# Where x, its transposes and the identity start within a 512-byte line of a partition

## What was changed

`fill` allocates an unused tile that brings the next tile's start to byte 480 of a 512-byte line. It is called before x and before v. With the starts above, `fill_x` takes 352 bytes and `fill_v` 160, so that x, xT_hi, xT_lo, ident and ident_b go from byte 128 to byte 480 of a line, ones_b from 384 to 224, and the small tiles behind it move by 352 bytes; v, k and the arena move by 512 in all and stay at byte 480. Nothing else differs.

```diff
+LINE, PHASE = 512, 480
...
+        def fill(name):
+
+            at = -(-nc.sbuf_base // 32) * 32
+            if (PHASE - at) % LINE:
+                sbuf(name, [P, (PHASE - at) % LINE // 4], F32)
+
+        fill("fill_x")
         x = sbuf("x", [P, TT, DIM], F32)
         xT = pair("xT", [P, KD, TOK])
         ident = sbuf("ident", [P, P], F32)
...
         r_first = sbuf("r_first", [P, TT], F32)
+        fill("fill_v")
         v = pair("v", [P, NM, HDIM])
         k = pair("k", [P, BATCH * CTX])
```

## The computation

```python
x = x + matmul(fake_quant(layernorm(x)), fake_quant(ctx))      # 8-bit quantised product
x = x + ffn(layernorm(x))        # 1792 rows in 56 blocks of 32: the argmax row of each block
x = x + attention(layernorm(x), ctx)    # 32 query heads, 8 key/value heads, head size 128
x = x + experts(layernorm(x))    # 8 experts of rank 16, the best one per token

# attention, for each key/value head with its 4 query heads
q = query @ Wq + bq
k_, v_ = split(kv @ Wkv + bkv, 2)
attn = softmax(q @ k_.T / sqrt(128))
x = x + (attn @ v_) @ Wo + bo
```

## Where the time went without the edit

| what | value |
|---|---|
| time, median of 3 runs (lowest to highest) | 660.29 us (657.98 to 660.82) |
| profiled execution: its own time, and its span | 661.02 us, 659.2 us |
| mean granted TensorE clock, share of full speed | 0.992 |
| TensorE matmuls (PE): busy | 634.8 us (96%) in 3114 instructions |
| TensorE weight loads (PEld): busy | 512.9 us (78%) |
| VectorE (DVE), ScalarE (ACT), GpSimd (POOL): busy | 424.8, 339.4, 294.4 us |
| chain that ended last: TensorE, issue, VectorE, ScalarE, GpSimd | 65%, 15%, 7%, 6%, 5% |

### Profiler output for the unedited kernel

How to read it: one execution, slowest core, us unless ns; L and a number is a source line. 1 busy time by engine, 2 the same in 40 slices (tenths; PEclk the granted TensorE clock), 3 DMA queues, 4 the chain that set the end, 5 groups by cost and what they waited for, 6 DMA issues and landing times.

```text
span 659.2 us, 9811 instructions
## 1 busy us (share of the span) xinstructions
PE 634.8 (96%) x3114; PEld 512.9 (78%) x3116; DVE 424.8 (64%) x928; ACT 339.4 (51%) x700; POOL 294.4 (45%) x260
## 2 busy tenths in 40 slices
PE   6989999999999979999999999999999999999997
PEld 4767788788878767887887888788788788788774
DVE  5883616677668477378368458548638647737855
ACT  3464423333333377467458448538637737735831
POOL 2430102211216178268358448539628727834800
PEclk9999999999999979999999999999999999999999
DMA  8303001312100210110102011011022012001301
GB/s 303 113 0 128 1 0 65 128 64 95 64 32 1 92 37 1 64 54 11 64 0 64 16 48 64 0 64 64 0 64 64 0 64 64 0 0 34 63 1 65
DMA packets 22220, 33.84 MB, mean 51 GB/s; under 512 B 5824, under 2 KB 6000, under 8 KB 22200
## 3 DMA queue, kind: packets, MB, share of 16 engines
q1 hardware_dynamic: 22192, 33.59, 15.7%
q10 hardware_dynamic: 8, 0.00, 0.0%
HBM read 32.53 MB, written 1.05 MB: 51 GB/s over the span
## 4 chain that ended last, share of the span: by engine, by line
PE 65%; issue 15%; DVE 7%; ACT 6%; POOL 5%; DMA 1%; POOLq 0%; DVEq 0%; ACTq 0%
PE bank L307 18%; PE bank L308 18%; PE bank L309 18%; PE bank L765 6%; POOL prob L452 3%; POOL wq_lo L443 2%; ACT prob L1147 2%; ACT probT_hi L1156 1%; ACT wo_hi L1126 1%; PE bank L578 1%; DVE o_lo L1553 1%; DVE probT_lo L1542 1%; DVE neg_max L1530 1%; DVE stats L1267 1%; POOL x L486 1%
## 5 line engine op out<-in xcount | busy, mean ns | idle before, releaser
L452 POOL TENSOR_TENSOR prob<-prob,exp_inv 128x512 f32<-128x512 f32 x128 | 133.4, 1043 | 95.8 <-DVE exp_inv L1537 95.2
L1147 ACT ACTIVATE prob<-bank,neg_bias 128x512 f32<-128x512 f32 x128 | 88.9, 694 | 70.5 <-DVE neg_bias L1532 69.9
L1542 DVE TENSOR_TENSOR probT_lo<-bank,probT_hi 128x512 fp32r<-128x512 f32 x128 | 87.8, 686 | 19.7 <-ACT probT_hi L1156 17.5
L1530 DVE TENSOR_REDUCE neg_max<-bank 128x1 f32<-128x512 f32 x128 | 87.6, 685 | 2.7 <-PE bank L309 0.5
L1156 ACT CAST probT_hi<-bank 128x512 fp32r<-128x512 f32 x128 | 75.1, 587 | 19.3 <-PE bank L765 17.1
L765 PEld LDWEIGHTS bank<-ident,prob 128*128 128x128 f32 x512 | 64.2, 142 | 25.3 <-POOL prob L452 9.3
L765 PE MATMUL bank<-ident,prob 128*128 128x128 f32 x512 | 78.6, 277 | 5.4 <-POOL prob L452 4.6
L307 PE MATMUL bank<-probT_hi,v_hi 128*128 128x512 f32 x128 | 58.1, 454 | 3.2 <-DVE probT_lo L1542 3.2
L1524 DVE SCALAR_TENSOR_TENSOR q_lo<-bank,bias_q,q_hi 128x512 fp32r<-128x512 f32 x32 | 24.0, 751 | 55.8 <-ACT q_hi L1132 55.8
L1132 ACT ACTIVATE q_hi<-bank,bias_q 128x512 fp32r<-128x512 f32 x32 | 22.1, 689 | 62.5 <-PE bank L309 50.8
L432 POOL TENSOR_TENSOR w_lo<-w_raw,w_hi 128x1024 fp32r<-128x1024 f32 x7 | 16.7, 2385 | 82.6 <-ACT w_hi L1092 82.6
(11 more groups left out here) (199 smaller groups left out, 1419.9 us busy)
## 6 DMA issues: line engine op xcount, KB each, us to landing
wq_raw<-in_L_xattn_Wq_dram SPq DMA_DIRECT2D x32, 256.0 KB, 3.3
wo_raw<-in_L_xattn_Wo_dram SPq DMA_DIRECT2D x32, 256.0 KB, 3.1
w_raw<-in_L_ffn_w_dram SPq DMA_DIRECT2D x7, 512.0 KB, 3.4
w_raw<-in_L_ffn_w2t_dram SPq DMA_DIRECT2D x7, 512.0 KB, 3.5
wk_raw<-in_L_xattn_Wkv_dram SPq DMA_DIRECT2D x2, 1024.0 KB, 9.2
ctx_raw<-in_ctx_dram SPq DMA_DIRECT2D x2, 512.0 KB, 5.3
wv_raw<-in_L_xattn_Wkv_dram SPq DMA_DIRECT2D x4, 256.0 KB, 6.0
x<-in_x_dram SPq DMA_DIRECT2D x2, 512.0 KB, 8.5
```

Source lines behind the costliest of these rows:

```text
L452: nc.gpsimd.tensor_tensor(prob[:, u % 4, :], prob[:, u % 4, :], exp_inv[:, u:u + 1].to_broadcast([P, CTX]), ALU.mult).then_inc(prob_made, 1)
L1147: nc.scalar.activation(prob[:, u % 4, :], s_bank(u), ACT.Exp, bias=neg_bias[:, u:u + 1], scale=SCALE, accum_out=exp_sum[:, u:u + 1]).then_ ...
L1530: nc.vector.tensor_reduce(neg_max[:, u:u + 1], s_bank(u), AX_X, ALU.max, negate=True).then_inc(nb_made, 1)
L1542: nc.vector.tensor_tensor(probT[quad % 2][1][:, :, j * P:(j + 1) * P], bank[2 + u % 2][:, :].rearrange("p (m n) -> p m n", m=MT), probT[qu ...
```

## Measured

The edit saved 0.76% of the run time.

The changed kernel takes 654.73 us (median of 6 runs, 653.91 to 656.25) against 660.76 us for the kernel before in the same comparison (657.98 to 661.12). The medians differ by 6.0 us. The ratio of the comparison is 0.9924, or 5.0 us, with a 95% interval of 0.9901 to 0.9946. The profiled execution has a span of 654.4 us (656.25 us by its own time), 4.8 us under the span of before, at the same mean granted clock of 0.992.

What follows compares the result with a forecast made beforehand. The prediction took TensorE to bound the kernel: 660.3 us less 2.7 us from 564 matmuls on xT, with 0 for the transposes and nothing for the other engines, gave 657.6 us, range 655.0 to 660.9 us.

Steps and rivals of the forecast that it cites:

- TensorE sets the pace, so its gain reaches the end: Whole kernel: TensorE is busy 634.8 of 659.2 us, so what its matmuls gain or lose reaches the end nearly whole.
- A few ns per matmul are read off the trace of before: Matmuls moving xT: 4 to 5 ns slower than those on byte-480 operands; 564 x 4.7 ns gains about 2.7 us.
- its own two stretches: Trace of before: 21 matmuls on xT begin 0.2343 us apart, 10 on w2 0.229 us apart.
- It is an effect of the byte at which the moving operand starts: Matmuls on xT: the 4 to 5 ns difference was taken as an effect of the moving operand's start byte.
- The transposes and the other engines give nothing: About 684 float32 transposes against ident: gain 0, 1 us possible; VectorE, ScalarE and GpSimd: nothing, being off the path.
- The sum of 2.7 us, 657.6 us: Whole kernel: 660.3 us less 2.7 us from the matmuls on xT gives 657.6 us.
- the undersized matmul term: 564 matmuls with xT as moving operand: 4.7 ns each, about 2.7 us gained.
- The likeliest case of the prediction: Whole kernel: a time within 0.5% of before, chance 0.59; faster by over 0.5% had 0.34, slower 0.07.
- The strongest way to the other side: Matmul order, not byte, explains the ns; 684 transposes reading ident lose 5 ns each, 3.4 us: 663.7 us; slower over 0.5%: 0.07.

## Afterwards

### Why the prediction was right in its direction and too small

The main cause of the measured 0.76% (5.0 us; 6.0 us between the medians) is that 564 float32r matmuls whose moving operand is xT got 5.5 ns shorter each by the mean distance of neighbours (233.7 to 228.2 ns), 3.1 us in all; the stretches in which they lie gained 3.4 us. Before the change xT started at byte 128 of a 512-byte line and the weights that it meets at byte 480; now both start at byte 480. With xT alone moved the kernel took 656.87 us, against 660.42 us of the kernel before in the same comparison, 3.5 us less, of which 3.2 us lie in stretches with the full clock. With all moved but xT it took 660.73 us, no less than before.

**TensorE sets the pace, so its gain reaches the end.** Right. A loop iteration of the attention has 48 matmuls on xT and became 0.26 us shorter, 5.4 ns for each.

**A few ns per matmul are read off the trace of before.** Right in method and a little small. The prediction set the distance of neighbours on xT (234.3 ns) against one on w2 (229 ns) and took 4.7 ns; its own two stretches differ by 5.3 ns, which would have made 3.0 us. The traces give 5.5 ns, or 6.0 ns if the stretches with these matmuls are taken whole. Medians of neighbours on xT are 232 to 236 ns where the bytes differ and 227 ns for most kinds where they agree; w2 stood between, as some matmuls with equal bytes are slow too.

**It is an effect of the byte at which the moving operand starts.** This step failed. That it gave the right sign and nearly the right size is luck: the change brought xT to the byte of its weights, and the trace of before could not tell that from a good byte. With every large tile at byte 128, xT unmoved, the kernel took 654.14 us and the matmuls on xT had a median of 389 ns (394 before). With v and k alone taken off the common byte in the changed kernel, it took 657.89 us instead of 654.73, six loop iterations became 1.47 us longer, and twelve value matmuls in a row slowed from 0.2264 to 0.2336 us each although only their weights had moved. So the start of the moving operand counts relative to that of the weights. An explanation by a single tile's byte would have advised to move 160 KB of tiles as readily as one pair, and would have called the unmoved xT slow.

The weights of the next matmul are loaded while the current one streams, so two reads by TensorE run side by side. That it is these two that must agree was seen in the kernel with v and k taken off: where a matmul on xT, at the byte of its own weights, is followed by one whose weights v_hi stand elsewhere, the next start comes 236 to 237 ns later in all seven places, against 226 to 227 ns with v_hi at the same byte. Other engines are not needed for it: where VectorE, ScalarE and GpSimd are mostly idle, the distance on xT is 233.8 ns with xT off and 227.5 ns with it level. How the two reads disturb each other inside the memory was not seen, and with xT_hi 256 bytes off the result was mixed. The Trainium skill, in "TensorE: Matmul & The Clock Gate", section "Step-by-step: what each phase is for", says that TensorE has two independent read ports, one for the streaming operand and one for the weights. These runs differ from that as far as independent means undisturbed: the relative start of the two costs 5.5 ns on the mean, and 10 ns in those seven places, in a matmul of 227 ns. The measurement decides.

**The transposes and the other engines give nothing.** Right. The transposes stayed at 272 ns with ident at byte 480. The prediction asked for a gain of theirs before the kernel could be faster by over 0.5%; it became so without one. All engines but TensorE kept their busy times within 0.2 us.

**The sum of 2.7 us, 657.6 us.** The median of 654.73 us lies just under the stated range of 655.0 to 660.9 us; the ratio of the comparison, 0.9924, puts the kernel at 655.3 us, just inside it. The profiled pair differs by 4.8 us. Of this, 2.7 us were forecast and 0.7 us is the undersized matmul term. The rest, 1.4 us, was no term of the prediction at all: the stretches in which TensorE is granted its lower clock level fell elsewhere. In the first 60 us the kernel gained 0.64 us, with a lower level that ended at 12.1 instead of 13.2 us. Nothing ties that to the change: in the eight traces it ended between 11.5 and 14.5 us, at 12.5 and 14.5 us in two kernels in which x and ident had not moved, and the kernel with xT alone moved lost 0.50 us there. Between 228 and 257 us the kernel gained 0.78 us, as 3.2 us of a stretch of 6.8 us at the lower clock now fell where GpSimd's probabilities set the pace. Besides, three of the six timed runs of the changed kernel had a mean clock of 0.997 and took about 654 us, where the other three took 655.5 to 656.3; the kernel before had no such run in 34. The likeliest case of the prediction, within 0.5%, was missed for these reasons together.

What stays open is why that clock mix differs. Mean clocks of 0.997 came in 4 of 6 runs with all large tiles at byte 128, in 2 of 10 with v and k moved off, and in none of 10 with xT alone moved and none of 10 with all moved but xT. Nothing here shows whether the start bytes of x and ident, the length of the kernel, or something outside it decides this.

The strongest way to the other side, transposes slowed by a start 32 past a multiple of 64, did not come: they have the same 272 ns.

### What to carry to other kernels

Where 128x512 float32r matmuls bound a kernel, give the tiles that TensorE streams and the tiles that it loads as weights the same start modulo 512 bytes; which byte it is made no difference between 128 and 480, and one small unused tile sets it. Expect about 5 to 6 ns in 227 per matmul that was off, less where keys were the moving operand (1.9 ns), and look for it before any edit by the distance of neighbouring starts for each moving tile. Where a change gains less than 1%, compare the granted clock stretch by stretch before giving it all to the change: here it carried about 1.4 of 4.8 us, and part of that is where the clock's steps happened to fall in this execution.

### What was unexpected of the hardware

- The cost of differing starts is graded: moving operand 0, 32, 64, 128 or 160 bytes from the weights modulo 512 gave medians of 227, 231, 233 to 236, 232 to 234 and 232 to 236 ns between neighbours on xT.
- Equal bytes do not explain every slow matmul. In the changed kernel, where the starts of all these operands agree, 31% of the neighbours are still 231 ns or more apart. The matmuls that do not move xT are 227.0 ns apart on the mean where the three other engines are mostly idle, and 231.4 ns where all three are mostly busy. The down projection's w_hi, hT_hi matmuls, with neither tile's byte changed, went from a median distance of 227 ns before to 235 ns after, which costs some 0.2 us, and were at 227 again with v and k at byte 128.
- The 128x128 float32 transposes (108 to 109 ns apart) had ident 160 bytes off its weights' line in one kernel and level with it in the other, and showed no difference.
